# Attention scores in four row tiles of 32 rows with one bank per head, and projections that share these banks

## What was changed

The scores become one matmul per head with 32 rows: head r of a quad sits in rows 32r to 32r+31 and writes bank r, so that the four heads of a quad are four row tiles with a bank each, and the two quads take two column ranges of it. q is scaled into a compact `qT` by one instruction, without the zeros (and without clearing them first). The mask is one instruction for all eight heads, and `score_filled` and `score_masked` count tiles, not quads. The banks of the projections and of the scores are now the same four, `ps_work`: a projection may run four banks ahead of its copy, and the first scores of a block wait until all projections of the stage A before it have been copied.

```diff
-        same_batch = sb("same_batch", [P, 4, P])
+        same_batch = sb("same_batch", [P, P])
...
-        qT_wide = sb("qT_wide", [P, 2, QUADS, 4, P])
-        scores = sb("scores", [P, 2, QUADS, 4, P])
+        qT = sb("qT", [P, 2, QUADS, P])
+        scores = sb("scores", [P, 2, NQ, QUADS, P])
         oT = sb("oT", [P, 2, PARTS, KD, P], F32R)
         ps_turn = psum("ps_turn", [P, 2, BANK])
-        ps_proj = psum("ps_proj", [P, 2, BANK])
-        ps_score = psum("ps_score", [P, QUADS, BANK])
+        ps_work = psum("ps_work", [P, NQ, BANK])
...
+                    if not first:
+                        pe.wait_ge(score_masked, TILES * (b - 1) + 1)
                     for i in range(KD):
-                        if not (first and i < 2):
-                            pe.wait_ge(proj_copied, PROJ * b + i - 1)
+                        if not first:
+                            pe.wait_ge(proj_copied, PROJ * b + i - 3)
                         for n, (k, a, v) in enumerate(terms):
-                            last = nc.tensor.matmul(ps_proj[:, i % 2, :], w_in[:, a, k, i * P:(i + 1) * P],
+                            last = nc.tensor.matmul(ps_work[:, i % NQ, :], w_in[:, a, k, i * P:(i + 1) * P],
                                                     hnT[:, v, k, :], start=(n == 0), stop=(n == len(terms) - 1))
...
                             n = KD + 2 * t + half
-                            pe.wait_ge(proj_copied, PROJ * b + n - 1)
+                            pe.wait_ge(proj_copied, PROJ * b + n - 3)
                             for i in range(2):
-                                last = nc.tensor.matmul(ps_proj[:, n % 2, i * QV:(i + 1) * QV],
+                                last = nc.tensor.matmul(ps_work[:, n % NQ, i * QV:(i + 1) * QV],
...
                         if t == 0:
                             pe.wait_ge(k_ready, b + 1)
+                            pe.wait_ge(proj_copied, PROJ * (b + 1 if last_block else b + 2))
                         pe.wait_ge(turn_copied, turns + t + 1)
+                        pe.wait_ge(score_masked, TILES * b + t + 1)
                         for quad in range(QUADS):
-                            n = 2 * TILES * b + 2 * t + quad
-                            pe.wait_ge(score_masked, n + 1)
-                            nc.tensor.matmul(ps_score[:, quad, :], k_exp[:, u, quad, t * P:(t + 1) * P],
-                                             qT_wide[:, t % 2, quad].rearrange("p h t -> p (h t)"),
-                                             start=True, stop=True).then_inc(score_filled, 1)
+                            for r in range(NQ):
+                                rows = slice(RT * r, RT * r + RT)
+                                last = nc.tensor.matmul(ps_work[:, r, quad * P:(quad + 1) * P],
+                                                        k_exp[rows, u, quad, t * P:(t + 1) * P],
+                                                        qT[rows, t % 2, quad, :], start=True, stop=True)
+                        last.then_inc(score_filled, 1)
                     def mix(t):
-                        pe.wait_ge(score_masked, 2 * TILES * b + 2 * t + 4)
+                        pe.wait_ge(score_masked, TILES * b + t + 2)
                         pe.wait_ge(oT_copied, TILES * b + t + 1)
                         for head in range(HEADS):
                             i, r = head // 2, head % 2
                             last = nc.tensor.matmul(
                                 ps_oT[r * DH:(r + 1) * DH, i, :],
                                 qv[:, u, t, i, 2 * SLICE + r * DH:2 * SLICE + (r + 1) * DH],
-                                scores[:, t % 2, head // 4, head % 4, :], start=True, stop=True)
+                                scores[:, t % 2, head % 4, head // 4, :], start=True, stop=True)
...
-                        nc.scalar.activation(xmT[:, i, :], ps_proj[:, i % 2, :], ACT.Identity,
+                        nc.scalar.activation(xmT[:, i, :], ps_work[:, i % NQ, :], ACT.Identity,
...
-                nc.vector.memset(qT_wide[:], 0.0).then_inc(qT_cleared, 1)
...
                     def spread_q(t):
                         dve.wait_ge(turned, turns + t + 1)
-                        for quad in range(QUADS):
-                            for r in range(4):
-                                rows = slice(32 * r, 32 * r + 32)
-                                inv = k_inv[rows, u, quad, t * IN_TILE:(t + 1) * IN_TILE]
-                                last = nc.vector.tensor_tensor(
-                                    qT_wide[rows, t % 2, quad, r, :].rearrange("p (b s) -> p b s", s=PATCH),
-                                    ps_turn[rows, t % 2, quad * P:(quad + 1) * P].rearrange("p (b s) -> p b s", s=PATCH),
-                                    inv.unsqueeze(2).broadcast_to([32, IN_TILE, PATCH]), ALU.mult)
-                        last.then_inc(turn_copied, 1)
+                        inv = k_inv[:, u, :, t * IN_TILE:(t + 1) * IN_TILE]
+                        nc.vector.tensor_tensor(qT[:, t % 2].rearrange("p q (b s) -> p q b s", s=PATCH),
+                                                ps_turn[:, t % 2, 0:QUADS * P].rearrange(
+                                                    "p (q b s) -> p q b s", q=QUADS, s=PATCH),
+                                                inv.unsqueeze(3).broadcast_to([P, QUADS, IN_TILE, PATCH]), ALU.mult
+                                                ).then_inc(turn_copied, 1)
                     def mask(t):
                         dve.wait_ge(oT_filled, TILES * b + t + 1)
-                        for quad in range(QUADS):
-                            dve.wait_ge(score_filled, 2 * TILES * b + 2 * t + quad + 1)
-                            nc.vector.tensor_tensor(scores[:, t % 2, quad],
-                                                    ps_score[:, quad, :].rearrange("p (h t) -> p h t", h=4),
-                                                    same_batch[:], ALU.mult).then_inc(score_masked, 1)
+                        dve.wait_ge(score_filled, TILES * b + t + 1)
+                        nc.vector.tensor_tensor(scores[:, t % 2],
+                                                ps_work[:, :, 0:QUADS * P].rearrange("p h (q t) -> p h q t", q=QUADS),
+                                                same_batch[:].unsqueeze(1).unsqueeze(1).broadcast_to(
+                                                    [P, NQ, QUADS, P]), ALU.mult).then_inc(score_masked, 1)
```

More of the change, by code:

```diff
@@ L816, in attention_block @@
         bias_ready = sem("bias_ready")
-        qT_cleared = sem("qT_cleared")
         normed = sem("normed")
@@ L839, in attention_block @@
         w_raw = qv[:, 1].rearrange("p t k c -> p (t k c)")[:, 0:KD * D].rearrange("p (k n) -> p k n", k=KD)
-        w_out_raw = scores[:].rearrange("p u q h t -> p (u q h t)").rearrange("p (k n) -> p k n", k=KD)
+        w_out_raw = scores[:].rearrange("p u h q t -> p (u h q t)").rearrange("p (k n) -> p k n", k=KD)
         A_TURNS, B_TURNS = 6, 4
@@ L897, in _ @@
                     pool.wait_ge(masked_ones, n + 1)
-                    v = same_batch[:].rearrange("p h (b s) -> p h b s", s=PATCH)
+                    v = same_batch[:].rearrange("p (b s) -> p b s", s=PATCH)
                     nc.gpsimd.affine_select(out=v, in_=v, compare_op=ALU.is_ge, fill=0.0, base=base,
-                                            pattern=[[0, 4], [step, IN_TILE], [0, PATCH]],
+                                            pattern=[[step, IN_TILE], [0, PATCH]],
                                             channel_multiplier=mul).then_inc(masked_ones, 1)
@@ L1070, in exp_k_copy_qv @@
                             nc.scalar.copy(qv[:, u, t, 2 * half:2 * half + 2, :],
-                                           ps_proj[:, n % 2, 0:2 * QV].rearrange("p (i c) -> p i c", i=2)
+                                           ps_work[:, n % NQ, 0:2 * QV].rearrange("p (i c) -> p i c", i=2)
                                            ).then_inc(proj_copied, 1)
@@ L1110, in _ @@
             def _(dve):
-                dve.sem_inc(score_masked, 2)
+                dve.sem_inc(score_masked, 1)
                 dve.sem_inc(out_added, 1)
@@ L1122, in _ @@
                 dve.wait_ge(setup, 2)
-                dve.wait_ge(qT_cleared, 1)
                 def layernorm(b):
```

## What the kernel has to compute

```python
x_mid = (x @ W_in + b_in).reshape(B, N, HEADS, DIM_HEAD).transpose(0, 2, 1, 3)   # 8 heads of 64
q = x_mid @ Wq                     # 64 -> 32
k = x_mid @ Wk                     # 64 -> 32
v = x_mid @ Wv                     # 64 -> 64
q = softmax(q, axis=-1)
k = softmax(k, axis=-2)            # over the 16 tokens of a batch
kv = einsum('bhns,bhnc->bhsc', k, v)
qkv = einsum('bhns,bhsc->bhnc', q, kv)
return qkv.transpose(0, 2, 1, 3).reshape(B, N, INNER) @ W_out + b_out
```

## Baseline

| what | value |
|---|---|
| time, median of 3 runs | 2336.33 us (2334.57 to 2338.11) |
| the profiled execution's own time | 2333.83 us |
| its span | 2332.2 us |
| TensorE busy over the span | 2182.9 us, 94% |
| VectorE busy over the span | 1119.6 us, 48% |
| ScalarE busy over the span | 1251.2 us, 54% |
| score matmuls L986, first and last start | 1481.5 and 1828.2 us |
| starts of GpSimd's bias addition L907 in two blocks that follow each other | 1617.10 and 1666.29 us |

### One profiled run, no edit

One profiled execution on the slowest core, in us unless ns is written; L12 is line 12 of the kernel. 1 busy time (PEld: TensorE's weight loads), 2 busy tenths in 40 slices (PEclk: granted clock), 3 DMA queues, 4 the chain that ended last, 5 costly groups with the idle time before them and its releaser, 6 DMA issues. The chain is left out here.

```text
span 2332.2 us, 40664 instructions
## 1 busy us (share of the span) xinstructions
PE 2182.9 (94%) x15856; PEld 1451.7 (62%) x15856; DVE 1119.6 (48%) x1755; ACT 1251.2 (54%) x1752; POOL 279.9 (12%) x279
## 2 busy tenths in 40 slices
PE   7999999999999999999999994999998667999998
PEld 4666786555555555555555553666665426888886
DVE  6666885422232222222222223777776644555553
ACT  4666778766666666666666652222222125666664
POOL 1111110000000000000000002010000003444432
PEclk9999999999999999999999996999999888999999
DMA  8999999121222212221212105000000126676764
GB/s 319 334 331 348 335 353 329 60 65 50 59 68 67 67 49 67 67 67 58 67 59 68 46 10 186 19 19 18 18 18 37 73 103 200 180 202 176 195 181 78
DMA packets 182569, 294.29 MB, mean 126 GB/s; under 512 B 9189, under 2 KB 116312, under 8 KB 171736
## 3 DMA queue, kind: packets, MB, share of 16 engines
q1 hardware_dynamic: 155352, 189.74, 24.8%
q0 software_dynamic: 27136, 103.41, 13.8%
HBM read 189.83 MB, written 103.28 MB: 126 GB/s over the span
## 5 line engine op out<-in xcount | busy, mean ns | idle before, releaser
L525 ACT ACTIVATE hidden<-ps_hid 128x1024 f32<-128x1024 f32 x416 | 403.7, 1022 | 354.1 <-PE ps_hid L387 354.1
L690 DVE TENSOR_TENSOR g_sb<-ps_g,g_sb 128x512 fp32r<-128x512 f32 x208 | 143.9, 692 | 684.8 <-ACT g_sb L533 684.8
L411 PE MATMUL ps_h<-wfold_b,g_sb 128*128 128x512 f32 x1536 | 387.6, 401 | 0.0
L411 PEld LDWEIGHTS ps_h<-wfold_b,g_sb 128*128 128x128 f32 x1536 | 278.4, 188 | 162.1 <-issue 106.5
L339 PE MATMUL ps_y<-xs,adjT 32*128 32x512 f32 (+1 forms) x5120 | 305.3, 394 | 8.6 <-DVE xs L611 8.6
L339 PEld LDWEIGHTS ps_y<-xs,adjT 32*128 32x128 f32 (+1 forms) x5120 | 238.6, 165 | 80.1 <-issue 19.2
L411 PE MATMUL ps_h<-wfold_a,g_sb 128*128 128x512 f32 x960 | 242.4, 401 | 0.0
L411 PEld LDWEIGHTS ps_h<-wfold_a,g_sb 128*128 128x128 f32 x960 | 173.9, 188 | 102.6 <-issue 67.8
L397 PE MATMUL ps_g<-hidden,w2pair 128*32 128x512 f32 x1664 | 222.4, 607 | 1.3 <-ACT y_out L475 1.3
L387 PE MATMUL ps_hid<-y_split,w1t 32*128 32x512 f32 x2496 | 201.7, 426 | 1.3 <-ACT hidden L525 1.3
L1640 PE MATMUL ps_hid<-pickedT,w_sb 128*128 128x512 f32 x768 | 192.3, 400 | 1.6 <-DVE pickedT L1749 1.6
(11 more groups left out here) (154 smaller groups left out, 2386.8 us busy)
## 6 DMA issues: line engine op xcount, KB each, us to landing
x_in<-in_x SPq DMA_DIRECT2D x32, 1656.0 KB, 11.2
y_dram<-y_out POOLq DMA_DIRECT2D x32, 1024.0 KB, 6.5
w_in<-in_L_ffn_w SPq DMA_DIRECT2D x32, 1024.0 KB, 6.3
y_dram<-y_out POOLq DMA_DIRECT2D x32, 640.0 KB, 8.0
y_turned<-y_dram SPq DMA_DIRECT2D x32, 640.0 KB, 5.5
y_turned<-y_dram SPq DMA_DIRECT2D x64, 256.0 KB, 2.9
y_turned<-y_dram SPq DMA_DIRECT2D x32, 512.0 KB, 4.6
wp_in<-in_L_tok_wp SPq DMA_DIRECT2D x32, 256.0 KB, 3.6
```

The costliest lines, as they stand in the source:

```text
L411: last = nc.tensor.matmul(ps_h[:, s, :], g_sb[:, u, a, cols], wfold_at(v, 2 * n + c), start=(n == 0 and c == 0 and m == 0), stop=(n == STE ...
L525: nc.scalar.activation(hidden[:, i % 2, 2 * half:2 * half + 2, :], ps_hid[:, 2 * half:2 * half + 2, :], ACT.Gelu).then_inc(gelu_done, 1)
L690: nc.vector.tensor_tensor(g_sb[:, i % 2, PART_LOW, :], ps_g[:, i % 2, :], high(g_sb[:, i % 2, PART_HIGH, :]), ALU.subtract).then_inc(g_low, 1)
```

## On the chip

The kernel now needs 1.8% less time.

The changed kernel takes 2292.18 us (median, 2291.94 to 2293.14) where the kernel before took 2336.1 us (2334.57 to 2338.11) beside it: ratio 0.9818, 95% interval 0.9804 to 0.9832, so 43.9 us less. The profiled execution took 2291.94 us; its span is 2290.3 us against 2332.2.

What follows compares the result with a forecast made beforehand. TensorE was taken to bound the attention (busy 46.3 of 50 us in a steady block). Seven blocks at 2.4 us and the last at 4 us made about 21 us less: 2315 us, 8 times in 10 between 2303 and 2327.

Steps and rivals of the forecast that it cites:

- Sixteen passes at 60 to 68 ns, 1.05 us a tile, so 3.5 us a block: TensorE's scores: sixteen row-tile passes take about 1.05 us a tile against 1.93, giving back 3.5 us a block of four tiles.
- The rival that row passes pay 189 ns each among full-array matmuls: Scores: row tiles don't overlap, 3 us a tile against 1.93; 32 tiles lose 35 us, 2371 us; slower had chance 0.04.
- VectorE's savings are mostly off the path in steady blocks: Attention: q in one piece saves VectorE 1.9 us a tile, but counts only where TensorE waits for VectorE.
- The four banks remove 1.7 us of waits a block, and most of it returns: Projections: TensorE's wait for copies goes, 1.7 us a block; most returns in waits before the scores.
- about 0.7 us in the wait for the last copy: Before a block's first scores: they wait for the last copy, guessed to end 0.7 us after the last projection.
- about 1 us because tile 1's scores wait for the whole mask of tile 0: Scores of tile 1: one set of banks leaves TensorE idle some 1 us, where two quads overlapped before.
- Net 2.4 us for each of seven blocks: Attention blocks other than the last: 2.4 us saved in each after gains and returned waits.
- the last, put at 4 us: Last block: 4 us saved, as no stage A lies between and VectorE's pieces stand on the path.

## Afterwards

### Why the prediction was wrong

The direction and the place were right, the size was not: 21 us were forecast and 43.9 came. The main cause of the gain is that TensorE's score passes became short (1.93 to 0.65 us a tile) together with VectorE's scaling of q, which fills the same stretch (2.3 to 0.4 us a tile), so that neither engine holds the other up there as long; the four banks, which let TensorE run further ahead of ScalarE's copies of the projections, add to it. A block, one turn of the loop, went from 49.2 to 44.4 us.

Each part is worth little without the others. With the row tiles alone (q in eight pieces, the projections in two banks) the kernel took 2324.85 us, 9.2 us less than before, and the shortest of its six blocks 47.4 us. Adding the four banks to that gave 2318.25 us and a shortest block of 47.2 us; adding the one q piece, 2313.68 us and 46.5 us; with both it was 2292.18 us and 44.4 us. With both, but each tile's score passes issued three times over, so that they are long again (1.55 us a tile), the shortest block was 47.4 us too.

- *Sixteen passes at 60 to 68 ns, 1.05 us a tile, so 3.5 us a block.* Mis-sized. The prices were taken from passes of 512 columns in row tiles and from passes of the same 128 columns in two column tiles, neither scaled to four tiles of 128 columns; half of the 68 ns of two tiles would have been 34 ns, an estimate near what a long row of passes showed (32 ns). Sixteen passes took 0.65 us, 41 ns each, so the scores gave back 1.28 us a tile, 5.1 us a block. With the passes issued three times over, 48 took 1.55 us, and the shortest block grew by 3.0 us for 3.6 us added: what TensorE spends on scores reaches the end at about five sixths. Passes to different rows need not alternate: with four in a row on the same rows in place of two, a tile's scores took 0.68 us. The rival that row passes pay 189 ns each among full-array matmuls fell with the 41 ns. The Trainium skill, "TensorE: Matmul & The Clock Gate", section "Measured speedup vs the span model", gives 3.07 times for four row tiles at 512 columns; by the trace it is 1.93/0.65 = 3.0 times for a tile's scores here, and 1.93/(1.55/3) = 3.7 times where passes follow without a break.
- *VectorE's savings are mostly off the path in steady blocks.* This step failed. It was read from VectorE's 36.7 busy us in 50, but in the stretch with scores (in the block shown for the kernel before, from the first q pieces at 1626.0 us to 1640.5 us) VectorE had hardly a break, and the mask of a tile stands behind the next tile's q pieces in its queue. With the eight pieces put back alone, TensorE waited 2.58 us for the first mask in place of 1.04, the shortest block took 2.8 us more, and the kernel 2318.25 us, about 27 us more. It holds better, though not fully, beside long scores: with the score passes three times over, the same pieces cost 1.3 us a block and 12.3 us in all. The Trainium skill, "TensorEngine Tiling (Array Packing)", section "PSUM Bottleneck", says that tiling makes TensorE faster but not the emptying of PSUM, which may become the bottleneck; the trace agrees, with the 1.04 us that TensorE now waits for the mask.
- *The four banks remove 1.7 us of waits a block, and most of it returns: about 0.7 us in the wait for the last copy, and about 1 us because tile 1's scores wait for the whole mask of tile 0.* Right: the two waits are 0.76 and 1.04 us. The 0.7 us was called a guess, so that its closeness is partly luck. What the banks remove was a little more than 1.7 us: with the projections alone put back to two of the four banks, with both waits still there, the shortest block took 2.1 us more, 1.7 us of them before the first scores and 0.4 us in the products with `W_in`. That kernel took 2313.68 us, about 23 us more, a part of it from the clock (below).
- *Net 2.4 us for each of seven blocks.* The terms as written, 3.5 + 1.7 - 0.7 - 1.0, make 3.5; the net was set 1.1 us lower without a term for it. With the measured scores, 5.1 in place of 3.5, the same sum is 5.1 us, and 4.8 us was measured. So 1.1 us of the error lies in that unstated discount and 1.6 us in the price of a pass, together a little more than the 2.4 us that were missing. That the corrected sum comes close does not save the step on VectorE, which the sum holds at nothing: with the eight pieces put back, the shortest block gained 2.0 us of the 4.8. Over the trace, seven blocks gave 33.4 us in place of 16.8, and the last, put at 4 us, gave 4.9. Another 3.6 us came from ahead of the loop, for which there was no term, 1.5 us of them before the attention begins.
- *The clock* was not in the sum. In the loop the granted clock stayed at 1.00 both before and after. With the eight pieces put back it fell to 0.5 for some us in all six blocks of the loop, with the two banks in four. Undoing these parts therefore costs more than their own time: 2.1 us a block for the two banks explains 6 x 2.1 = 13 us in the loop, and the four blocks in which the clock fell are longer by another 5.1 us together; the two in which it held are not. Where only the order of the score passes was changed it fell in two blocks as well, which are 0.9 and 1.4 us longer than the rest.

What stays open: why the clock held in some blocks and fell in others behind the same waits; why TensorE stood idle for 1.32 and 2.55 us ahead of the `W_in` products in two of six blocks with the scores three times over; whether a pass over 32 rows is cheap because four row tiles run beside each other or by itself; and what the four banks, or the one q piece, would give to the kernel before by themselves, which was not run. The nearest to the four banks by themselves is the kernel with the score passes three times over and q in eight pieces: 2336.25 us, as before the change (2333.72 us beside it).

### What to carry to other kernels

Where two engines fill the same stretch side by side, read who waits for whom in that stretch, not the busy share over a whole block: a part that is off the path today is on it as soon as the other is shortened, and shortening both can pay more than the sum of each alone (here 3.0 us a block for the banks and the q piece, 0.2 and 0.9 us alone, all with the row tiles). Matmuls that contract over 32 rows and carry zeros in the rest of the array are worth splitting into row tiles with a bank each, also when their passes get as short as 128 columns. Write a net figure only as a sum of named terms.

### What the runs showed of the hardware

Four row tiles of 32 rows took float32 passes of 128 columns at 41 ns each in a group of sixteen and at 32 ns each in a group of 48. The order of the passes among the tiles mattered little (0.68 us against 0.65).

The clock can fall inside a loop in which TensorE is busy nine tenths of the time. With the two banks (TensorE busy 44.8 of the 50 us from 1600) the 4 us from 1623 had a granted clock of 0.58, close to 1.2 of 2.4 GHz, behind waits of 1.62, 0.79 and 1.05 us in the same block; behind waits of 1.61, 0.78 and 1.04 us in the block before, it held at 1.00. In their attention the kernels before and after have such a stretch only where the last block waits for its q. The windows view of the kernel after (columns as in the earlier trace rows):

```profile
1766.00:1782.00 16.00, 7.46 (x72) 5.42 (x72) 10.23 (x14) 1.64 (x2) 0.00 (x0) 0.57 0.18 66
```

There TensorE stood still for 7.88 us before the first transposes, the clock over the 16 us is 0.57, and the first two tiles' scores took 1.24 us each, the last 0.73.
